# Attention loop: each score product ahead of the PV product of its own stream, instead of both PV products ahead of both scores

**Profile.** One profiled execution on the slowest core, in us unless ns is written; L12 is line 12 of the kernel. 1 busy time (PEld: TensorE's weight loads), 2 busy tenths in 40 slices (PEclk: granted clock), 3 DMA queues, 4 the chain that ended last, 5 costly groups with the idle time before them and its releaser, 6 DMA issues. The chain is left out here.

```text
span 2248.2 us, 24644 instructions; the slowest of 8 cores (2232.2 to 2248.2 us)
## 1 busy us (share of the span) xinstructions
PE 1773.0 (79%) x8992; PEld 684.8 (30%) x8992; DVE 685.2 (30%) x792; ACT 919.8 (41%) x1174; POOL 93.9 (4%) x181
## 2 busy tenths in 40 slices
PE   1378786898887897887896887766579998699993
PEld 1243221252221252221251221122134443244440
DVE  1304154215153314243314242325521211512115
ACT  0024746834746735746726846612311102111103
POOL 3100000000000000000000000000011100011000
PEclk9689787988887998987897987788689999799996
DMA  8711000001000001000000000070044420344101
GB/s 146 118 29 19 1 1 10 1 1 20 1 10 1 1 1 19 1 10 1 1 1 1 1 1 1 1 142 8 1 75 75 75 38 0 94 75 75 20 1 75
DMA packets 30803, 64.64 MB, mean 29 GB/s; under 512 B 3808, under 2 KB 3936, under 8 KB 30048
## 3 DMA queue, kind: packets, MB, share of 16 engines
q0 software_dynamic: 25376, 52.44, 14.1%
q1 hardware_dynamic: 5312, 10.63, 1.4%
HBM read 107.10 MB, written 8.39 MB: 51 GB/s over the span
## 5 line engine op out<-in xcount | busy, mean ns | idle before, releaser
L419 ACT ACTIVATE PT<-pp 128x1024 bf16<-128x1024 f32 x640 | 618.8, 1023 | 339.6 <-PE pp L408 337.9
L430 DVE TENSOR_TENSOR PT<-PT,masks_sb 128x1024 bf16<-128x1024 bf16 x256 | 312.8, 1225 | 517.8 <-ACT PT L419 517.7
L382 PE MATMUL pso<-PT,V 128*64 128x512 bf16 x640 | 280.9, 439 | 134.7 <-DVE PT L430 100.6
L404 PE MATMUL pp<-Q2T,K2T 64*128 64x512 bf16 x640 | 249.5, 425 | 81.8 <-ACT PT L419 73.2
L385 PE MATMUL pso<-PT,V 128*64 128x512 bf16 x640 | 286.9, 448 | 0.0
L391 PE MATMUL psd<-PT,onescol 128*1 128x512 bf16 x640 | 267.0, 417 | 0.0
L389 PE MATMUL psd<-PT,onescol 128*1 128x512 bf16 x640 | 266.6, 417 | 0.0
L408 PE MATMUL pp<-Q2T,K2T 64*128 64x512 bf16 x640 | 252.5, 430 | 0.0
L382 PEld LDWEIGHTS pso<-PT,V 128*64 128x64 bf16 x640 | 70.5, 110 | 332.3 <-issue 332.3
L296 PE MATMUL pp<-wv_sb,xT 128*128 128x256 bf16 x1024 | 141.6, 284 | 15.1 <-DMA wv_sb<-wv 15.0
L404 PEld LDWEIGHTS pp<-Q2T,K2T 64*128 64x128 bf16 x640 | 57.3, 95 | 237.5 <-issue 229.0
(11 more groups left out here) (103 smaller groups left out, 1749.1 us busy)
## 6 DMA issues: line engine op xcount, KB each, us to landing
wgb<-wg POOLq DMA_DIRECT2D x48, 256.0 KB, 4.9
wub<-wu POOLq DMA_DIRECT2D x48, 256.0 KB, 5.7
stg<-x POOLq DMA_DIRECT2D x32, 256.0 KB, 15.0
y<-y SPq DMA_DIRECT2D x4, 2048.0 KB, 6.9
wd_sb<-wd POOLq DMA_DIRECT2D x4, 1536.0 KB, 10.8
stg<-xq POOLq DMA_DIRECT2D x16, 256.0 KB, 11.4
masks_sb<-mk SPq DMA_DIRECT2D x1, 2048.0 KB, 11.4
wq_sb<-wq POOLq DMA_DIRECT2D x8, 256.0 KB, 4.2
```

Of the source, the lines that this page charges most:

```text
L382: e.matmul(ps_o[opar][0:64, :], V2[:, kc, ppar * 128:ppar * 128 + 64], PT[:, gpt, 0:512], start=first, stop=last)
L404: e.matmul(pp[par][:, 0:512], K2T[0:64, kc * 128:(kc + 1) * 128], Q2T[0:64, t * 512:(t + 1) * 512], start=True, stop=True)
L419: pool_cons.append(st('act', lambda e, par=par, gpt=gpt: e.activation(PT[:, gpt, :], pp[par][:], AF.Exp, scale=SCALE), waits=exp_waits, in ...
L430: msnap = st('dve', lambda e, gpt=gpt, t=t, rel=rel: e.tensor_mul(PT[:, gpt, :].rearrange("p (h q) -> p h q", h=2), PT[:, gpt, :].rearrang ...
```

**Timings so far.**

| | before |
|---|---|
| median of 3 runs | 2251.48 us |
| profiled execution | 2249.69 us |
| span of its slowest core (core 7) | 2248.2 us |
| spans of the 8 cores | 2232.2 to 2248.2 us |
| PE busy | 1773.0 us (79%) |
| ACT busy | 919.8 us (41%) |
| DVE busy | 685.2 us (30%) |
| exp, L419, x640 | 618.8 us, mean 1023 ns |
| mask product, L430, x256 | 312.8 us, mean 1225 ns |
| PE idle ahead of PV, L382 | 134.7 us, 100.6 of it released by the mask product on DVE |
| PE idle ahead of scores, L404 | 81.8 us, 73.2 of it released by the exp on ACT |
| granted PE clock, core 7 | 0.863 |

**Computes.**

```python
Q = einsum('bse,hed->bhsd', x, Wq) + bq     # K, V likewise
scores = einsum('bhsd,bhtd->bhst', Q, K) / sqrt(64)
scores = where(causal, scores, -inf)
o = einsum('bhst,bhtd->bhsd', softmax(scores), V)
x = layernorm(x + (o @ Wo + bo))
h = silu(x @ wg.T / 127) * (x @ wu.T / 127)  # hidden 3072
x = layernorm(x + h @ wd.T / 127)
```

**Change tried.** In each round the loop now goes through the streams once: S(A, j), its exp and mask, then PV(A, j-2), then S(B, j), its exp and mask, then PV(B, j-2). The waits of a PV product (for exp or mask of its chunk, and at the first chunk for the normalisation) are put on the score product of the same stream ahead of it; where that stream has no score product left they stay on the PV. Each stream waits for its own chunk only. The matmuls, exps and mask products are the same in number and shape. In short:

```diff
-                pk = j - 2
-                pv_tasks = [(t, t % 2, nkc) for (t, nkc) in streams
-                            if 0 <= pk < nkc]
-                pv_first = True
-                for (t, opar, nkc) in pv_tasks:
-                    pvw = []
-                    if pv_first:
-                        for (t2, opar2, nkc2) in pv_tasks:
-                            pvw.append(pv_ready[(t2, pk)])
-                            if pk == 0:
-                                pvw += [('s_dve_on', last_on[opar2]),
-                                        ('s_dve_rs', last_rs[opar2])]
-                        pv_first = False
+                for (t, nkc) in streams:
+                    opar = t % 2
+                    pk = j - 2
+                    hoist = []
+                    if 0 <= pk < nkc:
+                        hoist.append(pv_ready[(t, pk)])
+                        if pk == 0:
+                            hoist += [('s_dve_on', last_on[opar]),
+                                      ('s_dve_rs', last_rs[opar])]
+                    if j < nkc:
...
+                        user_done.append(st('pe', smm,
+                                            waits=[(f's_plc{u % 2}', u // 2)] + kq_ready + hoist,
+                                            inc=('s_pe_user', 1)))
+                        hoist = None
...
+                    if pk < 0 or pk >= nkc:
+                        continue
+                    pv_waits = hoist if hoist is not None else []
...
-                    pv_done[(t, pk)] = st('pe', pvmm, waits=pvw, inc=('s_pe_pv', 1))
-
-                for (t, nkc) in streams:
-                    opar = t % 2
-                    if j < nkc:
...
-                        user_done.append(st('pe', smm,
-                                            waits=[(f's_plc{u % 2}', u // 2)] + kq_ready,
-                                            inc=('s_pe_user', 1)))
...
+                    pv_done[(t, pk)] = st('pe', pvmm, waits=pv_waits, inc=('s_pe_pv', 1))
```

More of the change, by code:

```diff
@@ L437, in build_full, with pvmm @@
                             pv_ready[(t, kc)] = es
+                    if pk < 0 or pk >= nkc:
+                        continue
+                    pv_waits = hoist if hoist is not None else []
+                    def pvmm(e, kc=pk, opar=opar, gpt=slot_of[(t, pk)], ppar=ppar,
+                             nkc=nkc):
+                        first, last = kc == 0, kc == nkc - 1
+                        e.matmul(ps_o[opar][0:64, :],
+                                 V2[:, kc, ppar * 128:ppar * 128 + 64],
+                                 PT[:, gpt, 0:512], start=first, stop=last)
+                        e.matmul(ps_o[opar][64:128, :],
+                                 V2[:, kc, ppar * 128 + 64:ppar * 128 + 128],
+                                 PT[:, gpt, 512:1024], start=first, stop=last,
+                                 tile_position=(0, 64), skip_group_check=True)
+                        e.matmul(ps_den[opar][0:1, :], onescol[:], PT[:, gpt, 0:512],
+                                 start=first, stop=last)
+                        return e.matmul(ps_den[opar][64:65, :], onescol[:],
+                                        PT[:, gpt, 512:1024], start=first, stop=last,
+                                        tile_position=(0, 64), skip_group_check=True)
+                    pv_done[(t, pk)] = st('pe', pvmm, waits=pv_waits, inc=('s_pe_pv', 1))
                 if j == 1:
```

**Outcome.** Change in run time: -5.9%.

| | before | after |
|---|---|---|
| median | 2251.19 us | 2121.01 us |
| profiled execution: span of its slowest core | 2248.2 us | 2119.9 us |
| granted PE clock, medians of the two dies | 0.867, 0.864 | 0.903, 0.905 |
| ACT idle ahead of the exps | 339.6 us | 216.3 us |
| PE idle ahead of scores and of PV | 81.8 + 134.7 us | 119.0 + 20.6 us |

The ratio is 0.9412, with a 95% interval of 0.9382 to 0.9443: 132 us less by the ratio, 130 us by the two medians. The granted clock is the share of TensorE's full 2.4 GHz that it was given, so 0.50 is 1.2 GHz.

The account below looks back on a forecast made before the run. Neither engine was full in two-stream rounds, a mask loop through PV set single-stream rounds, and ACT idled at restarts. Savings of 51, 42 and 16 us, about 109 off 2251 us, gave 2142 us, range 2095 to 2190 us.

Parts of the forecast that it names:

- The shorter loop: Single-stream rounds: scores ahead of PV take 0.65 us out of the mask loop, two rounds from 3.69 to 3.04 us.
- the single-stream term of 42 us: Single-stream rounds: the shorter mask loop over eight double rounds a pair, 64 in all, gives 42 us.
- Some more where the clock is at half: Single-stream rounds: a further saving beyond the 42 us where TensorE's clock is at half; no size given.
- The spacing: Two-stream rounds: evenly spaced scores take two rounds from 4.25 to about 3.85 us, 51 us over 8 pairs.
- The cost of the added changes from scores to PV: Two-stream rounds: a second change each round, 0.31 against 0.23 us; TensorE needs 1.92 us, just over ACT's 1.89.
- The restart: After the normalisation: scores restart first and stream A no longer waits for B's, 2 us a pair, 16 us.
- The way to slower: TensorE binds two-stream rounds, 256 changes cost 20 us, nothing returns: 2271 us; chance of slower by over 2% 0.03.

**Why the prediction was right, and which terms were off.**

**The outcome and its main cause.** Forecast: 2142 us, 2095 to 2190, faster by over 2% with 0.90. Measured: 2121.01 us, 0.9412 of before. Two things carry it. In the rounds with one stream the scores no longer wait behind a PV product, and the kernel with this order in those rounds alone took 2176.12 us (77 us less). In the rounds with two streams the scores are spaced evenly, and a kernel with the streams alternating and waiting each for itself, but the old order in the single-stream rounds, took 2188.94 us (64 us less). Both together give 132 us by the ratio, 130 by the medians. The first is the larger, though the intervals of the two ratios touch: its four executions took 2172.5 to 2180.6 us, those of the second 2187.4 to 2192.4.

**The shorter loop: right, and to the digit.** The prediction took the PV product's 0.65 us out of a loop of mask, PV, scores, exp, mask, 3.69 us for two exps, and forecast 3.04 us. The loop before, timeline of all engines (the exp between the scores and the mask starts at 1022.81):

```profile
1021.61 0.38 PE L382 MATMUL pso<-PT,V 128*64 128x512 bf16 x1 [0.65 <-DVE PT L430]
...
1022.26 0.39 PE L404 MATMUL pp<-Q2T,K2T 64*128 64x512 bf16 x1
...
1023.93 1.22 DVE L430 TENSOR_TENSOR PT<-PT,masks_sb 128x1024 bf16<-128x1024 bf16 x1 [0.47 <-ACT PT L419]
...
1025.30 0.38 PE L382 MATMUL pso<-PT,V 128*64 128x512 bf16 x1 [0.65 <-DVE PT L430]
```

The trace after has 3.04 us, with the exps released by the scores and the scores by the mask. With the mask's wait moved from the scores back to the PV product, in the same matmul order, the last eight exps of a pass went from 11.7 to 9.9 us and the kernel took 2094.63 us. There a loop with the PV product in it takes 3.70 us again, but spans three rounds in place of two, and VectorE is busy for 3.50 of the 3.70 us. So the loop is shown, and not only read off.

**The step that was mis-sized: the single-stream term of 42 us took the full-clock loop for every pass.** "Some more where the clock is at half" stood beside it without a number. Measured: 64.4 us in the last eight exps of the 16 passes, and 16.1 us between the passes, which the sum didn't have. Before the change, TensorE's clock fell in nearly every pass. The windows of three stretches of the kernel before on core 7 show it (PE, PEld, DVE, ACT busy us with counts, POOL, granted clock, DMA share, GB/s); the first two are one pass and what follows it, the third is a pass whose clock held:

```profile
545.00:560.00 15.00, 10.79 (x44) 2.29 (x42) 8.05 (x8) 7.63 (x8) 0.00 (x0) 0.62 0.00 0
560.00:565.00 5.00, 2.12 (x8) 0.37 (x8) 0.88 (x1) 4.41 (x9) 0.00 (x0) 0.50 0.00 0
875.00:889.00 14.00, 8.23 (x48) 2.55 (x48) 8.90 (x8) 7.67 (x8) 0.00 (x0) 1.00 0.01 1
```

Same program, same order: the last eight exps took 14.3 us at 1.00 and 15.1 to 16.4 us in the others but one (14.7, where the clock fell late), 15.7 on average. The change brings each to 11.7 us. Of this 14.3 - 11.7 = 2.6 us a pass is the loop, 16 x 2.6 = 42 us, the predicted term; 15.7 - 14.3 = 1.4 us is the clock, 22 us. After the change the same stretches on core 7 read:

```profile
510.00:523.00 13.00, 9.72 (x60) 2.94 (x58) 9.48 (x9) 8.84 (x10) 0.00 (x0) 1.00 0.00 1
523.00:528.00 5.00, 1.58 (x11) 0.36 (x10) 1.08 (x1) 4.67 (x9) 0.00 (x0) 1.00 0.00 0
```

The projections behind a pass then start at full clock. The first K products of one pair, before:

```profile
643.23 7.04 PE L319 MATMUL pp<-xT,wk_sb 128*128 128x512 bf16 x22
```

and after:

```profile
596.78 5.35 PE L319 MATMUL pp<-xT,wk_sb 128*128 128x512 bf16 x24
```

22 matmuls in 7.04 us against 24 in 5.35 us (each row counts as far as its view reached). That the clock is a cause and no by-product is shown by the old order with one idle-time matmul added per single-stream round: 2230 us, 21 us faster with more work, its last eight exps at clock 1.00 and about 14.3 us in all passes.

**The spacing: right in kind, a third less than forecast.** The prediction gave the even spacing 51 us (16 double rounds a pair, each from 4.25 to 3.85 us). In the second passes 41 exps at 0.974 us in place of 1.06 save 3.6 us each pass; in the first passes the stretch up to the last eight exps went only from 18.5 to 18.0 us. It begins with the clock at 0.64 and 0.67 for ten microseconds (that of core 7 from 493 to 503 us after the change), and at half clock one stream and chunk takes TensorE 1.63 us (497.66 to 499.29 us) against ScalarE's 0.94, in whatever order; the prediction had warned of this without a number. Where the clock stays at 1.00 the spacing shows: four first passes of the kernel with the spacing alone took 16.0 to 16.2 us, the only such pass before 17.5. 8 x (3.6 + 0.5) = 33 us. The cost of the added changes from scores to PV was sized rightly: 0.97 us a stream and chunk against the 0.96 forecast, and TensorE is the bound as it said. The Trainium skill, page "TensorEngine Tiling (Array Packing)", section "Key Properties", says that changing the tiling mode drains TensorE. The trace agrees in kind: from scores (64-row tiles) to PV 0.31 to 0.32 us from start to start, from scores to scores 0.23 us; the rows show the longer distance, not the drain itself.

**The restart: right, as far as a subtraction shows it.** 16 us were forecast for scores that restart ahead of the PV products and for stream A not waiting for B's normalisation. The second passes save 5.5 us up to their last eight exps, 3.6 of it the spacing, so 1.9 us a pair, 15 us. With both streams' waits joined again the kernel took 2135.55 us, 14.5 us more by the medians, with intervals that overlap; only 6.6 us of that lies in the stretches that hold the restart, and 4.8 us between the passes.

**Why the sum held.** 33 + 15 us were measured for 67 us forecast, 64 for 42, and 16 for nothing: errors of -19, +22 and +16 us, so about 128 us where 109 were forecast. That the first two cancel is luck and not part of the account; the third is what is left, and it is the clock again. The way to slower (the added changes cost 20 us and nothing returns) failed at its first step: TensorE had 0.28 us a round to spare before the change, since a round took 4.25 / 2 = 2.12 us and its own work 2 x 0.65 + 0.23 + 0.31 = 1.84 us.

**What to carry to other kernels.**

When an in-order queue holds a consumer of old data (PV) ahead of a producer for another engine (scores), write down the loop that goes through both, with each duration from the timeline; whatever stands in the loop and isn't needed there is its full duration lost, and a wait placed on the producer for the consumer's sake is such an item too (2094.63 us with it moved, 2121.01 us without). Then count the rounds that the loop spans, because its time is shared out among them: 3.69 us over two rounds before, 3.04 over two after, 3.70 over three with the wait on the PV product behind the scores, which was the fastest. Spread the producer's work evenly when the engine that it feeds could run back to back. And count the clock as a term of its own: look at the granted clock of the stretch with the idle times and of the dense stretch behind it, and compare passes of the same code at either level before taking one loop length for all.

**What the runs showed of the hardware that was not expected.**

**Short idle times were enough for half clock.** In the kernel before, TensorE's longest idle time in the single-stream rounds of one pass (its first ones start at 543 us), before the clock fell, was 1.57 us, and the matmuls behind it turn slow within 0.4 us (timeline of TensorE, core 7):

```profile
546.23 0.39 PE L404 MATMUL pp<-Q2T,K2T 64*128 64x512 bf16 x1
...
548.19 0.38 PE L382 MATMUL pso<-PT,V 128*64 128x512 bf16 x1 [1.57 <-DVE PT L430]
...
548.53 0.58 PE L389 MATMUL psd<-PT,onescol 128*1 128x512 bf16 x1
```

The granted clock was 1.00 up to 548 us, 0.64 in the next two microseconds and 0.50 (1.2 GHz of 2.4) in the two behind them. The Trainium skill, page "TensorE: Matmul & The Clock Gate", section "A second HAM failure mode: psum-queue depth-cycling", tells of a kernel in which small idle times between groups of matmuls make the clock go to and fro between its two levels; the trace agrees.

**Extra matmuls made a kernel faster.** 128 added matmuls of 128x32 weights and 512 columns, whose results nothing reads, took the kernel before from 2250.87 to 2230 us; with 256 of them it was 2231.2 us. The clock over the last exps of a pass went from 0.62 (one pass of the kernel before) to 1.00 (the same pass with one extra matmul a round).
